# A mixture of experts on chosen rows: 23 tiles of sorted tokens in place of eight dense experts

## The chip, the core and the metric

The kernel runs on one core of a Trainium2 chip. The metric is device time in microseconds (us) of one execution. TensorE (PE) multiplies, VectorE (DVE) and ScalarE (ACT) work on the results, GpSimd (POOL) does a few small steps, and SyncE's queue (SP) starts the DMA transfers. The five run side by side and meet at semaphores.

## What is computed

Six blocks over 1024 tokens of 512 features (32 sequences of 32), each with a layer norm ahead and a residual behind it. The change touches only the last one, a mixture of experts with a shared expert beside it:

```python
logits = xf @ router_w                         # 1024 x 8
probs = jax.nn.softmax(logits, axis=-1)
topw, topi = jax.lax.top_k(probs, 2)
combine = jnp.zeros((n, E)).at[jnp.arange(n)[:, None], topi].add(topw)
h = jax.nn.silu(jnp.einsum('nd,edf->nef', xf, w1))       # w1: 8 x 512 x 512
ye = jnp.einsum('nef,efd->ned', h, w2)                   # w2: 8 x 512 x 512
routed = jnp.einsum('ne,ned->nd', combine, ye)
gate, up = (xf @ shared_gate_up) halves of 512 each
shared = sigmoid(xf @ shared_gate_w) * ((silu(gate) * up) @ shared_down)
return x + routed + shared
```

Six of a token's eight weights in `combine` are zero. The reference computes all eight experts for every token.

## The kernel before

Tokens lie on the 128 partitions, in 8 tiles (`T`) of 128 tokens; `X[:, t, :]` is the residual stream. A product needs the features on the partitions, so a tile is turned by four PE transposes first. Products run at higher than the engine's fast precision: each operand is split into a high part in the rounded format fp32r and a low remainder, and `split_product` issues three matmuls (high x high, low x high, high x low; lines 609 to 611) for each 128 x 128 by 128 x 512 block. A product of 128 tokens by a 512 x 512 matrix is thus 12 matmuls. ACT writes the high part (a copy with rounding), DVE the low part (a subtraction).

Weights come as units of 512 x 512 (1 MB). `load_unit` (SP, line 498) puts unit u into raw buffer `W[u % 2]` once DVE has split the unit that was there (`w_split`). ACT copies it to `Wh` (line 1048, waits for the load and for the last product with the unit that `Wh` held), DVE subtracts to `Wl` (line 1434), PE waits for that. `Wh`, `Wl` have two slots too.

The last block begins with `turn`: output products of the attention ahead, the norm, and the transposes of `T1` (job `t8`), with half of the first expert's hidden features between the last transposes. Then the router's rows (`rrow`), the other half (`h3`), the router's logits per token (`r6`), and on DVE `route`: softmax, the top two (`sel`), and the weights `cw`. For each of the 8 experts PE then computes hidden features of all 1024 tokens (2 groups of 512 tokens x 4 chunks, ACT applies silu) and 8 output tiles, which `weighted` (DVE, line 1716) adds to `X` with the token's weight, zero or not. After the experts come the shared gate (`sg`), up (`su`) and down (`os`). SP stores each tile of `X` when its `os` is added.

The order of PE's jobs and their PSUM banks (8) stands in `plan()`: a job takes the next bank and waits until the job that held it has been read out. ACT and DVE take the same order in program text, and each engine works its own list strictly in order.

Of the kernel before, what the change touches and what calls it, by code (L numbers as in the profile page):

```python
# [7 lines left out]
ALU = mybir.AluOpType  # L8
# [4 lines left out]
U8 = mybir.dt.uint8  # L13

P = 128
# [20 lines left out]
NTMP = 4  # L36

# [21 lines left out]
def constants():  # L59
# [6 lines left out]
    for m in range(4):  # L66
# [9 lines left out]


# [3 lines left out]
         + [f"5.w{i}.{b}" for b in range(E) for i in (1, 2)] + ["5.gate", "5.up", "5.down"])  # L81
# [38 lines left out]
def plan():  # L120
# [124 lines left out]
    turn(lambda t: J.add(("x5", t), "dve", unit="4.o"), "t8", lambda g: features(("h3", 0), "dve", "5.w1.0", g, True))  # L245
    for b in range(E):
        if b == 0:
            rows("rrow")
        for g in range(0 if b else 1, G):
            features(("h3", b), "dve", f"5.w1.{b}", g, True)  # L250
        if b == 0:
            J.add(("r6",), "dve")
        for t in range(T):
            J.add(("o6", b, t), "dve", unit=f"5.w2.{b}")
    for g in range(G):
        features(("sg",), "act", "5.gate", g)
# [7 lines left out]
def build(nc, x, ctx, ctx_t, ctx_last, mask, units, vecs, rows, scalars, small, small2, jbd, con, out):  # L264
    J = plan()

    with ExitStack() as stack:
# [19 lines left out]
        Wl = sb("Wl", [P, NW, C, D], F32R)  # L287
        B1h = nc.alloc_sbuf_tensor_at("B1h", [P, C, TOK], F32R, offset=area_at)
# [29 lines left out]
        PL = sb("PL", [P, 2, PB])  # L318
        PS = stack.enter_context(nc.psum_tensor("PS", [P, 8, 512], F32))
# [12 lines left out]
        rank_in = area(3 * 4096, 2, T, E * E)  # L332
        ident = cst[:, 0:P]
        convm = cst[:, CON["shift"][0]:CON["shift"][0] + P]

        def con_(name):
            a, n = CON[name]
            return cst[:, a:a + n]

# [17 lines left out]
        w_full = [sem(f"w_full{i}") for i in range(NW)]  # L357
# [71 lines left out]
        ring = [key for key in J.hi if key[0] in ("h1", "h3")]  # L429
# [46 lines left out]
        vrow = XN  # L476

# [12 lines left out]

        block = stack.enter_context(nc.Block())

        @block.sync
        def _(sp):
            def load_unit(u):
                if u >= NW:
                    sp.wait_ge(w_split, u - NW + 1)
                sp.dma_start(W[:, u % NW, :, :], units[u]).then_inc(w_full[u % NW], 16)
# [73 lines left out]
            for b in range(BATCH):  # L572
# [6 lines left out]
                if b >= 1:  # L579
                    v = b - 1  # L580
                    if v >= NVR:
                        sp.wait_ge(ready, J.ready["o4", v - NVR])
                    sp.dma_start(vrow[0:1, v % NVR, :], VL[v:v + 1, :]).then_inc(vrow_in[v % NVR], 16)
            v = BATCH - 1
            sp.wait_ge(ready, J.ready["o4", v - NVR])
            sp.dma_start(vrow[0:1, v % NVR, :], VL[v:v + 1, :]).then_inc(vrow_in[v % NVR], 16)
            for u in range(28, len(UNITS)):
                load_unit(u)
                if u == 29:
                    load_row(5, "wo_b")  # L590
            for t in range(T):
# [5 lines left out]
        def _(pe):  # L597
# [4 lines left out]
            def wait_unit(name):  # L602
                u = UNIT[name]
                pe.wait_ge(w_split, u + 1)
                return Wh[:, u % NW, :, :], Wl[:, u % NW, :, :]
# [21 lines left out]
            def feature_major(name, w, src, g):  # L627

                for m in range(C):
# [14 lines left out]
            def turn(product, name, first=None):  # L644
# [365 lines left out]
            turn(out5, "t8", lambda: feature_major(("h3", 0), wait_unit("5.w1.0"), T1, 0))  # L1010
            for b in range(E):
                if b == 0:
                    per_token_rows("rrow", T1, "router")
                w = wait_unit(f"5.w1.{b}")
                for g in range(0 if b else 1, G):
                    feature_major(("h3", b), w, T1, g)
                if b == 0:
                    per_token("r6", "rrow", E + 1)
                w = wait_unit(f"5.w2.{b}")
                for t in range(T):  # L1020
                    wait(("h3", b, t // TG, C - 1))
                    token_major(("o6", b, t), w, B1, t)
            for n, unit in (("sg", "5.gate"), ("su", "5.up")):
                w = wait_unit(unit)
                for g in range(G):
                    feature_major((n,), w, T1, g)
# [6 lines left out]
        def _(act):  # L1033
# [7 lines left out]
            def split_high(u):  # L1041
# [3 lines left out]
                act.wait_ge(w_full[u % NW], 16 * (u // NW + 1))  # L1045
                if u >= NW:
                    act.wait_ge(ready, J.last[UNITS[u - NW]])
                nc.scalar.copy(Wh[:, u % NW, :, :], W[:, u % NW, :, :]).then_inc(w_high, 1)  # L1048
# [231 lines left out]
            next_after("4.q")  # L1280
            for g in range(G):
# [16 lines left out]
            high_after_func(("h3", 0), ACT.Silu, None, groups=[0])  # L1298
# [4 lines left out]
            for b in range(E):  # L1303
                high_after_func(("h3", b), ACT.Silu, None, groups=range(0 if b else 1, G))
                next_after(f"5.w1.{b}")
                if b == 0:
                    act.wait_ge(bias_ready, soft["r6"])
                    nc.scalar.activation(tiny[:, 6, :], tiny[:, 6, :], ACT.Exp).then_inc(exp_ready, 1)
                    nc.scalar.activation(tiny[:, 12, 0:T], tiny[:, 12, 0:T], ACT.Exp, scale=-1.0).then_inc(exp_ready, 1)
                next_after(f"5.w2.{b}")  # L1310
# [591 lines left out]
```

## Time and profile before

| | us |
|---|---|
| median of 3 runs | 2015.12 (2014.44 to 2020.5) |
| the profiled execution | 2014.45 |
| its span, first to last instruction | 2012.7 |
| PE busy | 1825.9 (91%) |
| DVE, ACT, POOL busy | 919.2, 612.5, 109.9 |

So 1.75 us of the profiled execution lie outside its span, and it is 0.67 us under the median. A busy time of matmuls counts each from its start to its modelled end, and they overlap: the pace of a stage is read from the distance of starts, or from how often a result is taken off. Idle time of an engine matters only where the chain that ended last passes through it.

### The profile page before, as it was taken

Reading aid. Unit: us, or ns where it says so; the run is one execution under the profiler, and the core shown is the slowest. Engines: PE = TensorE matmul, PEld = TensorE weight load, DVE = VectorE, ACT = ScalarE, POOL = GpSimd, SP = SyncE. Lnnn points to the kernel's source line nnn. Section 1 sums busy time; section 2 is a strip of 40 time slices with the busy share of each in tenths; the row PEclk is TensorE's granted clock in tenths of the full one; section 3 lists DMA queues with packets and bytes.
Section 4 is the critical chain, followed back from the end, with each engine's and each line's share of the span. In section 5 each row is a group of like instructions: output and inputs, shape, how many; then the busy total and the mean of one; then the engine's idle time right before and its main releaser. Section 6 shows DMA issues by size and latency. Waiting matters only on the chain.

```text
span 2012.7 us, 39104 instructions
## 1 busy us (share of the span) xinstructions
PE 1825.9 (91%) x17620; PEld 1489.5 (74%) x17620; DVE 919.2 (46%) x1385; ACT 612.5 (30%) x1144; POOL 109.9 (5%) x111
## 2 busy tenths in 40 slices
PE   5889789998848999899999999989955999999999
PEld 3635668886647888688888888867744788888887
DVE  4414654344255655545555545555144543333323
ACT  2211343234324121234333333432411233223321
POOL 1300510000001000200000000003000100000000
PEclk9999689999959999999999999998965999999999
DMA  5395001111100111111111111110100011111101
GB/s 187 126 373 190 22 22 48 63 48 40 45 4 22 42 42 63 43 33 43 33 34 39 38 33 35 43 50 29 54 25 4 22 42 42 64 42 42 63 22 42
DMA packets 43174, 113.42 MB, mean 56 GB/s; under 512 B 4320, under 2 KB 21088, under 8 KB 36480
## 3 DMA queue, kind: packets, MB, share of 16 engines
q1 hardware_dynamic: 43008, 110.92, 16.1%
q8 instruction: 139, 2.28, 0.5%
q14 instruction: 27, 0.22, 0.0%
HBM read 108.74 MB, written 2.10 MB: 55 GB/s over the span
## 4 chain that ended last, share of the span: by engine, by line
PE 81%; issue 7%; DVE 7%; ACT 3%; POOL 1%; DMA 0%; SPq 0%; POOLq 0%; DVEq 0%; ACTq 0%
PE PS L609 23%; PE PS L610 22%; PE PS L611 22%; PE PS L837 2%; PE PS L974 2%; PE PS L943 1%; PE PS L716 1%; PE PS L737 1%; PE PS L976 1%; PE PS L851 1%; PE PS L958 1%; ACT SCP L1078 1%; DVE bns L1372 1%; PE PS L624 1%; DVE Wl L1434 1%
## 5 line engine op out<-in xcount | busy, mean ns | idle before, releaser
L609 PE MATMUL PS<-T1h,Wh 128*128 128x512 f32 x768 | 305.1, 397 | 17.0 <-DVE T1l L1448 11.9
L610 PE MATMUL PS<-T1l,Wh 128*128 128x512 f32 x768 | 303.2, 395 | 0.0
L611 PE MATMUL PS<-T1h,Wl 128*128 128x512 f32 x768 | 303.2, 395 | 0.0
L609 PE MATMUL PS<-Wh,B1h 128*128 128x512 f32 x608 | 238.7, 393 | 0.0
L611 PE MATMUL PS<-Wh,B1l 128*128 128x512 f32 x608 | 236.8, 389 | 0.0
L610 PE MATMUL PS<-Wl,B1h 128*128 128x512 f32 x608 | 236.7, 389 | 0.0
L1048 ACT CAST Wh<-W 128x2048 fp32r<-128x2048 f32 x51 | 97.3, 1908 | 287.1 <-PE PS L611 276.5
L609 PEld LDWEIGHTS PS<-T1h,Wh 128*128 128x128 f32 x768 | 147.3, 192 | 49.5 <-DVE T1l L1448 13.0
L1434 DVE TENSOR_TENSOR Wl<-W,Wh 128x2048 fp32r<-128x2048 f32 x51 | 116.9, 2291 | 146.3 <-ACT Wh L1048 146.3
L610 PEld LDWEIGHTS PS<-T1l,Wh 128*128 128x128 f32 x768 | 147.2, 192 | 30.6
L611 PEld LDWEIGHTS PS<-T1h,Wl 128*128 128x128 f32 x768 | 146.7, 191 | 31.2
L1448 DVE TENSOR_TENSOR B1l<-SCP,B1h 128x512 fp32r<-128x512 f32 x112 | 76.3, 691 | 191.1 <-ACT B1h L1105 184.4
L1716 DVE SCALAR_TENSOR_TENSOR X<-PS,cw,X 128x512 f32<-128x512 f32 x136 | 100.7, 749 | 110.5 <-PE PS L611 109.2
L609 PE MATMUL PS<-CTh,Wh 128*128 128x256 f32 x512 | 148.0, 289 | 0.6 <-ACT SCP L1236 0.6
L610 PE MATMUL PS<-CTl,Wh 128*128 128x256 f32 x512 | 144.6, 282 | 0.0
L611 PE MATMUL PS<-CTh,Wl 128*128 128x256 f32 x512 | 144.5, 282 | 0.0
L611 PEld LDWEIGHTS PS<-Wh,B1l 128*128 128x128 f32 x608 | 114.1, 188 | 24.1
L609 PEld LDWEIGHTS PS<-Wh,B1h 128*128 128x128 f32 x608 | 114.2, 188 | 23.5 <-DVE X L1716 0.4
L610 PEld LDWEIGHTS PS<-Wl,B1h 128*128 128x128 f32 x608 | 114.2, 188 | 23.1
L1326 POOL TENSOR_TENSOR rs<-ve,half 128x1 f32<-128x1 f32 (+1 forms) x64 | 50.2, 785 | 1425.2 <-DVE ve L1387 1096.6
L1767 DVE COPY pool_area<-PS 128x512 f32<-128x512 f32 x64 | 44.3, 692 | 165.7 <-PE PS L611 165.7
L609 PE MATMUL PS<-Wh,CTh 128*128 128x512 f32 x256 | 103.4, 404 | 0.0
(243 smaller groups left out, 3006.3 us busy)
## 6 DMA issues: line engine op xcount, KB each, us to landing
W<-units_dram SPq DMA_DIRECT2D x51, 1024.0 KB, 4.8
pool_area<-ctx_t_dram SPq DMA_DIRECT2D x32, 512.0 KB, 4.1
T1f<-ctx_dram SPq DMA_DIRECT2D x25, 512.0 KB, 6.4
H<-ctx_t_dram SPq DMA_DIRECT2D x15, 516.0 KB, 7.9
T1f<-ctx_t_dram SPq DMA_DIRECT2D x12, 516.0 KB, 7.7
pool_area<-ctx_dram SPq DMA_DIRECT2D x7, 512.0 KB, 6.1
pool_area<-ctx_t_dram SPq DMA_DIRECT2D x5, 516.0 KB, 8.7
X<-x_dram SPq DMA_DIRECT2D x8, 256.0 KB, 4.9
```

The costliest lines, as they stand in the source:

```text
L609: nc.tensor.matmul(out_, a[0], b[0], start=first, stop=False)
L610: nc.tensor.matmul(out_, a[0], b[1], start=False, stop=False)
L611: return nc.tensor.matmul(out_, a[1], b[0], start=False, stop=last)
L624: mm = nc.tensor.transpose(o_[:, c * P:(c + 1) * P], src(t)[:, c * P:(c + 1) * P], ident)
L837: mm = nc.tensor.matmul(bk[js, hl, hb * SEQ:(hb + 1) * SEQ], a[hs, hb, ts], k[hs, hb, ts], start=(i == 0), stop=(i == len(pairs) - 1))
L974: nc.tensor.matmul(out_, Vb[v % 2][:, k, hs], PT4[v % 2][:, k, ps], start=(k == 0), stop=False)
L1048: nc.scalar.copy(Wh[:, u % NW, :, :], W[:, u % NW, :, :]).then_inc(w_high, 1)
L1326: nc.gpsimd.tensor_tensor(rs[:, t, 0:n], ve[:, t, 0:n], half[:, 0:n], ALU.pow).then_inc(power_ready, 1)
L1434: nc.vector.tensor_tensor(Wl[:, u % NW, :, :], W[:, u % NW, :, :], Wh[:, u % NW, :, :].bitcast(F32), ALU.subtract).then_inc(w_split, 1)
L1448: nc.vector.tensor_tensor(lo, src, hi.bitcast(F32), ALU.subtract).then_inc(dve_drained, 1)
L1716: nc.vector.scalar_tensor_tensor(X[:, t, :], banks(key), cw[:, t, e:e + 1], X[:, t, :], ALU.mult, ALU.add).then_inc(dve_drained, 1)
L1767: nc.vector.tensor_copy(Vb[b % 2][:, k, :], banks(("v4", b, k))).then_inc(dve_drained, 1)
```

## The change

The eight dense experts go. Each token's row is copied, once for each of its two experts, to a place in DRAM where rows of one expert stand together, padded to whole tiles of 128: at most (2048 + 8 x 127) / 128, that is 23 tiles (`NT`), and always all 23 are computed. The steps are these.

- The shared gate takes the place of the first expert's features in and behind `turn`; the shared up product follows the router, ahead of all experts. The norm `n8` now writes `H`, which keeps the normed rows.
- PE sums `sel` over tokens with constant matrices (job `pos`, 16 small matmuls); DVE makes of that the place of each row (`idx`), the expert of each tile (`eid`), and the two weights of a token (`slot_w`).
- 23 stores on SP, within the attention over the context, clear the DRAM area `xs_dram`. POOL scatters `H` there with 16 indirect DMAs of 128 rows.
- For each tile SP reads its expert's number into a register (TENSOR_LOAD) and loads that expert's `w1` and `w2` (1 MB each): 46 loads instead of 16. For the tiles, weights have four slots, two of them in memory that `T1` and the gate's features leave.
- For each tile PE transposes the rows (`xt`), multiplies by `w1` (`m1`), transposes the hidden rows (`mt`) and multiplies by `w2` (`m2`); ACT applies silu and copies `m2` to `YS`, SP stores it to `ys_dram`.
- After the last store POOL gathers each token's two rows with 16 indirect DMAs, and DVE adds them to `X` with their weights. The product `os` follows `m2` on PE directly.

```diff
-    turn(lambda t: J.add(("x5", t), "dve", unit="4.o"), "t8", lambda g: features(("h3", 0), "dve", "5.w1.0", g, True))
-    for b in range(E):
...
+    turn(lambda t: J.add(("x5", t), "dve", unit="4.o"), "t8", lambda g: features(("sg",), "act", "5.gate", g))
+    rows("rrow")
+    for m in range(C):
+        J.add(("sg", 1, m), "act", unit="5.gate")
+        if m == 0:
             J.add(("r6",), "dve")
+    J.add(("pos",), "dve")
     for g in range(G):
         features(("su",), "dve", "5.up", g, True)
+    J.add(("xt", 0), "dve", split=True)
+    for i in range(NT + 1):
+        if i < NT:
+            J.add(("m1", i), "act", unit=f"6.w1.{i}")
+        if i + 1 < NT:
+            J.add(("xt", i + 1), "dve", split=True)
+        if i >= 1:
+            J.add(("m2", i - 1), "act", unit=f"6.w2.{i - 1}")
+        if i < NT:
+            J.add(("mt", i), "dve", split=True)
...
             def load_unit(u):
+                if before_in_slot(u) is not None:
+                    sp.wait_ge(w_split, before_in_slot(u) + 1)
+                elif u >= TILE0:
+                    sp.wait_ge(tmp_ready, tmps["su", G - 1, C - 1])
...
+                    e = sp.value_load(eid[0:1, int(i):int(i) + 1], min_val=0, max_val=E - 1)
+                    src = experts[bass.ds(e, 1), int(w[1]) - 1].rearrange("e p c d -> (e p) c d")
+                sp.dma_start(raw(u), src).then_inc(w_full[slot(u)], 16)
...
+            sp.wait_ge(eid_ready, 1)
+            for k in range(NW6):
+                load_unit(TILE0 + k)
+            sp.wait_ge(scattered, 16 * TOP * T)
+            for i in range(NXS):
+                load_tile(i)
...
+            transpose_in(0)
+            for i in range(NT + 1):
+                if i < NT:
+                    wait(("xt", i))
+                    tile_product(("m1", i), f"6.w1.{i}", (XTh, XTl), i)
+                if i + 1 < NT:
+                    transpose_in(i + 1)
+                if i >= 1:
+                    wait(("mt", i - 1))
+                    tile_product(("m2", i - 1), f"6.w2.{i - 1}", (HTh, HTl), i - 1)
+                if i < NT:
+                    wait(("m1", i))
+                    transpose_rows(("mt", i), HS[:, i % NHS, :])
...
+            pool.wait_ge(zeroed, 16 * NT)
+            pool.wait_ge(idx_ready, 1)
...
+                    nc.gpsimd.indirect_dma_start(rows_in, bass.IndirectOffsetOnAxis(idx[:, k, t:t + 1], 0),
+                                                 H[:, t, :], None).then_inc(scattered, 16)
...
+            for n in range(TOP * T):
+                if n >= T:
+                    pool.wait_ge(gather_used, n - T + 1)
+                nc.gpsimd.indirect_dma_start(H[:, n % T, :], None, rows_out,
+                                             bass.IndirectOffsetOnAxis(idx[:, n % TOP, n // TOP:n // TOP + 1], 0)).then_inc(gathered[n % T], 16)
...
+                    nc.vector.scalar_tensor_tensor(X[:, t, :], H[:, n % T, :], slot_w[k][:, t:t + 1], X[:, t, :],
+                                                   ALU.mult, ALU.add).then_inc(gather_used, 1)
```

On ACT, an expert before stood as sixteen steps of features, then the weights of both its units (its last features and the two copies):

```order
L1099 ACTIVATE SCP<-PS 128x512 [waits dve_drained,ready]
L1105 CAST B1h<-SCP 128x512 [waits act_step]
L1099 ACTIVATE SCP<-PS 128x512 [waits dve_drained,ready]
L1105 CAST B1h<-SCP 128x512 [waits act_step] x2
L1048 CAST Wh<-W 128x2048 [waits ready,w_full0]
L1048 CAST Wh<-W 128x2048 [waits ready,w_full1]
```

Now a tile in the middle of the 23 has six steps (silu, high part of the next tile's rows, a unit, `m2` to `YS`, high part of the hidden rows, a unit), and the next tile's six follow:

```order
L1520 ACTIVATE pool_area<-PS 128x512 [waits ready]
L1514 CAST XTh<-PS 128x512 [waits ready]
L1239 CAST Wh<-W 128x2048 [waits ready,w_full1]
L1528 COPY pool_area<-PS 128x512 [waits ys_out1,ready]
L1514 CAST HTh<-PS 128x512 [waits ready]
L1239 CAST W6h<-pool_area 128x2048 [waits ready,w_full2]
```

A weight copy now comes once in three ACT steps, and it stands ahead of steps that PE waits for.

On SP, from the end of the attention over the context to the last store, before:

```order
L586 DMA XN<-SCP 1x16x32 [waits ready]
L498 DMA W<-units_dram 128x2048 [waits w_split] x2
L504 DMA row<-rows_dram 128x512 [waits bias_added]
L498 DMA W<-units_dram 128x2048 [waits w_split] x21
L593 DMA out_dram<-X 128x512 [waits dve_drained] x8
```

Now, one tile in the middle (rows of a later tile, a unit, the store of a result, a unit):

```order
L717 DMA pool_area<-xs_dram 128x512 [waits ready]
L610 TENSOR_LOAD eid [waits w_split]
L610 ISA x2
L612 ISA
L612 DMA W<-units_dram 128x2048
L722 DMA ys_dram<-pool_area 128x512 [waits act_drained]
L610 TENSOR_LOAD eid [waits w_split]
L610 ISA x2
L612 ISA
L612 DMA pool_area<-units_dram 128x2048
```

Where one load of a unit stood alone, each now has a register load and three register steps ahead of it, and loads and stores of rows lie between.

On POOL the program before ended with the small powers of the norm `n8`; now the scatter and the gather stand behind them:

```order
L1539 TENSOR_TENSOR rs<-ve,half 128x1 [waits base_ready] x8
L1575 DMA xs_dram<-H,idx 2944x512 [waits idx_ready,zeroed]
L1575 DMA xs_dram<-H,idx 2944x512 x15
L1583 DMA H<-ys_dram,idx 128x512 [waits ys_out2,ys_out1,ys_out0]
L1583 DMA H<-ys_dram,idx 128x512 x7
L1583 DMA H<-ys_dram,idx 128x512 [waits gather_used] x8
```

POOL issued no DMA before; it issues 32 now.

## Rows read from the trace of the kernel before

**Rows 1.** The page: the span, and the chain that ended last by engine.

```profile
span 2012.7 us, 39104 instructions
PE 81%; issue 7%; DVE 7%; ACT 3%; POOL 1%; DMA 0%; SPq 0%; POOLq 0%; DVEq 0%; ACTq 0%
```

**Rows 2.** Stretches: length, busy us by engine (instructions), granted clock, DMA share, GB/s.

```profile
1617.40:1987.70 370.30, 370.30 (x1636) 306.64 (x1635) 138.60 (x168) 106.93 (x151) 0.00 (x0) 1.00 0.13 43
1987.70:2012.70 25.00, 21.75 (x96) 17.66 (x95) 7.99 (x11) 0.62 (x1) 0.00 (x0) 0.98 0.22 84
```

**Rows 3.** Timeline of DVE in an expert: start, us, line; output tiles added to X.

```profile
1669.56 0.75 DVE L1716 SCALAR_TENSOR_TENSOR X<-PS,cw,X 128x512 f32<-128x512 f32 x1 [1.14 <-PE PS L611]
1672.28 0.75 DVE L1716 SCALAR_TENSOR_TENSOR X<-PS,cw,X 128x512 f32<-128x512 f32 x1 [1.97 <-PE PS L611]
```

**Rows 4.** Timeline of DVE, the last instruction.

```profile
2009.49 0.75 DVE L1716 SCALAR_TENSOR_TENSOR X<-PS,cw,X 128x512 f32<-128x512 f32 x1 [1.97 <-PE PS L611]
```

**Rows 5.** Landing of the 8 stores of a tile (256 KB) to out_dram.

```profile
DMA to landing us min/median/max: 2.0/2.0/2.0
```

**Rows 6.** PE at and behind its wait for the last transposed tile: stretch, then timeline.

```profile
1598.60:1602.60 4.00, 3.94 (x10) 3.18 (x11) 2.30 (x2) 0.78 (x1) 0.00 (x0) 0.57 0.00 0
...
1594.78 1.03 PE L624 MATMUL PS<-cst,XN 128*128 128x128 f32 x8
1598.66 0.78 PE L609 MATMUL PS<-T1h,smh 128*128 128x512 f32 x1 [2.85 <-DVE T1l L1448]
...
1599.66 0.63 PE L611 MATMUL PS<-T1h,sml_low 128*128 128x512 f32 x1
1600.09 0.63 PE L609 MATMUL PS<-T1h,smh 128*128 128x512 f32 x1
```

**Rows 7.** Timeline of ACT where its steps stand back to back.

```profile
1595.47 1.13 ACT L1105 CAST B1h<-SCP 128x512 fp32r<-128x512 f32 x2
1596.50 1.07 ACT L1068 CAST T1h<-PS 128x512 fp32r<-128x512 f32 x2
1597.46 1.92 ACT L1048 CAST Wh<-W 128x2048 fp32r<-128x2048 f32 x1
```

**Rows 8.** The raw weight buffer W, whole run: ns min/median/max, and landing.

```profile
L498 SPq DMA_DIRECT2D W<-units_dram x51: 327/328/580, 5.8 to 1928.2; - x51
L1048 ACT CAST Wh<-W x51: 1885/1911/1933, 12.7 to 1966.5; 128x2048 fp32r<-128x2048 f32 x51
L1434 DVE TENSOR_TENSOR Wl<-W,Wh x51: 2276/2293/2293, 20.8 to 1968.4; 128x2048 fp32r<-128x2048 f32 x51
DMA to landing us min/median/max: 4.6/4.8/11.6
```

**Rows 9.** Timeline of DVE, two low parts of transposed tiles.

```profile
1597.33 1.28 DVE L1448 TENSOR_TENSOR T1l<-PS,T1h 128x512 fp32r<-128x512 f32 x2
```

**Rows 10.** Stretches in the first attention, which streams context from DRAM.

```profile
100.00:160.00 60.00, 52.09 (x299) 21.20 (x299) 10.97 (x37) 10.84 (x33) 0.00 (x0) 0.97 0.99 377
110.00:120.00 10.00, 8.57 (x50) 3.48 (x50) 1.95 (x7) 2.14 (x6) 0.00 (x0) 1.00 1.04 399
140.00:150.00 10.00, 8.57 (x56) 3.73 (x53) 1.71 (x7) 2.11 (x6) 0.00 (x0) 1.00 0.99 366
```

**Rows 11.** Timelines of PE, ACT and DVE around the router.

```profile
1616.89 0.66 PE L674 MATMUL PS<-cst,XN 9*128 9x9 f32 x8
1620.45 1.28 ACT L1308 ACT_TABLE_LOAD   x1
1622.67 0.16 DVE L1688 COPY tiny<-PS 128x8 f32<-128x8 f32 x1
1627.12 0.22 DVE L1706 TENSOR_REDUCE tiny<-tiny 128x8 f32<-128x64 f32 x1
1628.33 0.20 DVE L1826 RECIPROCAL cw<-tiny 128x8 f32<-128x8 f32 x1
```

**Rows 12.** Groups of POOL, whole run: count, busy us, mean ns.

```profile
L1326 POOL TENSOR_TENSOR rs<-ve,half 128x1 f32<-128x1 f32 (+1 forms) x64 | 50.2, 785 | 1425.2 <-DVE ve L1387 1096.6 <-DVE ve L1384 294.0 <-DVE ve L1379 34.6
L1334 POOL TENSOR_TENSOR X<-X,row 128x512 f32<-128x512 f32 x32 | 40.7, 1307 | 0.0
```

**Rows 13.** Waits of SP's queue, whole run: us in total, times, longest us.

```profile
SPq L583 <- PE PS L976: 412.3, 29, 24.4
```

More of the change, by code:

```diff
@@ L80, with tile_order @@
          + ["3.q", "3.k", "3.v", "3.o", "4.q", "4.k", "4.v", "4.o"]
-         + [f"5.w{i}.{b}" for b in range(E) for i in (1, 2)] + ["5.gate", "5.up", "5.down"])
+         + ["5.gate", "5.up"])
+TILE0 = len(UNITS)
+def tile_order():
+    order = [("w1", 0)]
+    for i in range(1, NT):
+        order += [("w1", i), ("w2", i - 1)]
+    return order + [("w2", NT - 1)]
+UNITS += [f"6.{w}.{i}" for w, i in tile_order()] + ["5.down"]
+DOWN_ROW = TILE0
+EXPERT_ROW = TILE0 + 1
 UNIT = {name: i for i, name in enumerate(UNITS)}
@@ L261, in plan, with build @@
     return J
-def build(nc, x, ctx, ctx_t, ctx_last, mask, units, vecs, rows, scalars, small, small2, jbd, con, out):
+def build(nc, x, ctx, ctx_t, ctx_last, mask, units, vecs, rows, scalars, small, small2, jbd, con, dis, xs_dram, ys_dram, out):
     J = plan()
@@ L642, in token_major, with turn @@
                 mm.then_inc(ready, 1)
[L644 removed]
+            def turn(product, name, first=None, xn=xn):
                 for t in range(T):
@@ new lines, in _ @@
+            pe.wait_ge(sel_ready, 1)
+            pe.wait_ge(dis_in, 16)
+            wait_banks(("pos",))
+            at = banks(("pos",))[:, 0:T * E]
+            n_of = banks(("pos",))[:, T * E:T * E + E]
+            sel = tiny[:, 5, :]
+            nc.tensor.matmul(at, d_("earlier"), sel, start=True, stop=False)
+            for t in range(T - 1):
+                nc.tensor.matmul(at[:, (t + 1) * E:].rearrange("p (t e) -> p t e", e=E), d_("ones"),
+                                 bc(sel[:, t * E:(t + 1) * E].unsqueeze(1), P, T - 1 - t, E), start=False, stop=t == T - 2)
@@ new lines, in _, with transpose_rows @@
+            for t in range(T):
+                mm = nc.tensor.matmul(n_of, d_("ones"), sel[:, t * E:(t + 1) * E], start=t == 0, stop=t == T - 1)
+            mm.then_inc(ready, 1)
+            w = wait_unit("5.up")
+            for g in range(G):
+                feature_major(("su",), w, T1, g)
+            def transpose_rows(key, src):
+                wait_banks(key)
+                for c in range(C):
+                    mm = nc.tensor.transpose(banks(key)[:, c * P:(c + 1) * P], src[:, c * P:(c + 1) * P], ident)
+                mm.then_inc(ready, 1)
@@ L1832, in _ @@
-            next_after("5.gate")
+            route("r6", E + 1, False)
+            te = lambda row: tiny[:, row, :].rearrange("p (t e) -> p t e", e=E)
+            sel, place, over, one = te(5), te(2), te(3), te(7)
+            tiles, first_tile, end_tile = (tiny[:, 4, i * E:(i + 1) * E] for i in range(3))
+            last_slot, both, first_slot = (tiny[:, 8, i * T:(i + 1) * T] for i in range(3))
+            slot_w = [tiny[:, 9, k * T:(k + 1) * T] for k in range(TOP)]
+            dve.wait_ge(dis_in, 16)
@@ new lines, in _ @@
+            dve.wait_ge(ready, J.ready["pos",])
+            at = banks(("pos",))[:, 0:T * E].rearrange("p (t e) -> p t e", e=E)
+            n_of = banks(("pos",))[:, T * E:T * E + E]
+            link(nc.vector.tensor_tensor(over, bc(n_of.unsqueeze(2), P, E, T), bc(d_("full").unsqueeze(1), P, E, T), ALU.is_gt))
+            link(nc.vector.reduce_sum(tiles, over, AX_X))
+            link(nc.vector.tensor_tensor(over, bc(tiles.unsqueeze(1), P, E, E),
+                                         con_("before").rearrange("p (e f) -> p e f", f=E), ALU.mult))
@@ new lines, in _ @@
+            link(nc.vector.reduce_sum(first_tile, over, AX_X))
+            nc.vector.scalar_tensor_tensor(place, bc(first_tile.unsqueeze(1), P, T, E), float(P), at,
+                                           ALU.mult, ALU.add).then_inc(dve_drained, 1)
+            dve.wait_ge(dve_drained, J.drain["pos",][1])
+            link(nc.vector.scalar_tensor_tensor(place, place, 1.0, sel, ALU.add, ALU.mult))
+            step(nc.vector.reduce_max(last_slot, place, AX_X))
+            link(nc.vector.reduce_sum(both, place, AX_X))
@@ new lines, in _ @@
+            step(nc.vector.tensor_tensor(first_slot, both, last_slot, ALU.subtract))
+            step(nc.vector.tensor_scalar(idx[:, 1, :], last_slot, 1.0, None, ALU.subtract))
+            fence()
+            nc.vector.tensor_scalar(idx[:, 0, :], first_slot, 1.0, None, ALU.subtract).then_inc(idx_ready, 1)
+            link(nc.vector.tensor_tensor(end_tile, tiles, first_tile, ALU.add))
+            past = rank_in[0:1, 1, :, :].rearrange("p t n -> p (t n)")[:, 0:NT * E].rearrange("p (i e) -> p i e", e=E)
```

279 lines of the change are left out of this document (207 added, 72 removed).

## The prediction

> **What bounds the kernel now.** I read the page first, then the stretches of the last block, then timelines inside it. The chain that ended last is PE for 81% [rows 1]. The stretch from the first output product of the experts to the last shared product shows PE busy in all of its 370.3 us at the full clock, with DVE and ACT at about a third and the DMA engines at 13% [rows 2]. So matrix work is what this block costs, and everything else has room. The pace of that work is read off DVE: two output tiles are taken off 2.72 us apart [rows 3], which is 12 matmuls at 0.227 us. A unit over all 1024 tokens is 8 such products, 21.8 us, and the 16 expert units are 16 x 21.8 = 348 us. The end follows 3.2 us behind the start of the last addition, at 2009.49 [rows 1, 4]: 0.75 us, an issue, 2.0 us of landing [rows 5].
>
> **What is removed and what PE gets.** 348 us of PE go. The 23 tiles bring 46 products of 2.72 us and 46 times four transposes. Eight transposes take 1.03 us [rows 6], so four some 0.45 with the pipeline. A tile is 2 x 2.72 + 2 x 0.45 = 6.35 us of PE, 146 us in all. If PE alone set the pace, the block would lose 200 us. The question is what a tile costs the others.
>
> **A tile on each engine.** ACT: two weight copies at 1.92, four steps of about 0.52 (two casts in 1.13 and the next 1.03 later [rows 7]): 5.9 us, and some waits. DVE: two weight remainders at 2.29 [rows 8] and two low parts at about 0.62 (two in 1.28 [rows 9]): 5.8 us. The DMA engines: two units of 1.049 MB, 0.262 MB of rows in, 0.262 MB out, 2.62 MB. The trace has one place where they are full, the first attention: 377 GB/s over 60 us, and 366 to 399 in single stretches of 10 us [rows 10]. At 399 a tile is 6.6 us, at 366 7.2. So four engines need 5.8 to 7.2 us, and the DMA engines, which were at 13%, become the longest. I take 7.2, the slowest full stretch, because stores mix with loads here and a loop that passes through four engines seldom runs at the best rate of one.
>
> Does the loop of a weight slot hold that? A slot is free when DVE has split its unit; then SP reads the expert's number, issues (0.33), the unit lands (4.8 alone [rows 8], more in a crowd), ACT copies (1.92), DVE subtracts (2.29). Four slots serve two tiles, so the loop may take 14.4 us. Copy, subtraction and issue are 4.6; 9.8 us remain for the register load, landing and queueing. With two units in flight at 366 GB/s a landing is 2 x 1.05 / 0.366 = 5.7 us plus some fixed time. A register load of SP is not in this trace. Its lower end is nothing, its upper end 2.0 us, what the shortest round trip to DRAM takes [rows 5]; I take 1.0, and at either end the loop closes. SP itself: two register loads, four issues, some 3.3 us per tile at my value and 5.3 at the upper end.
>
> Tile phase: the first tile has no `m2` ahead (2.72 + 0.45, silu 0.7, 0.45, 4.3 us), then 22 tiles at 7.2, 158.4, then the last `m2` with the wait for its transposed rows, 4.1: **166.8 us**.
>
> **Up to the first tile.** I place the new order on the clock of the trace. The shared gate takes the place of the first expert's features on PE, so its last product ends where those ended, at 1617.5, since `r6` (0.66 us [rows 11]) only moves ahead of three of its products. ACT applies one function to the gate where it had two steps before. `route` starts on DVE at about 1609.3 in place of 1622.67; `sel` is there by 1613.5 and hidden. The rest of `route` waits for ACT's exponential, which stands behind the last silu of the gate (1618.1) and a table load of 1.28 us [rows 11]: 1619.7. Four steps of DVE (1.0 us, 1627.12 to 1628.13 before [rows 11]) end at 1620.7. PE's 16 small matmuls cost 1.3 us by the eight of `r6` (0.66); I take 2.0, until 1619.5. Eleven small DVE steps at 0.25 make `idx` at 1623.5; seven to eight more make the weights of a token. These steps run while PE does the shared up product (1619.5 to 1641.3), and PE needs no result of them.
>
> The scatter is 16 indirect DMAs on POOL, and POOL issued none before. Call the time of one c. It can't be under an issue of SP, 0.33 [rows 8]; POOL's shortest steps take 0.785, one that passes over a whole tile 1.31 [rows 12]. Issue and landing of a 256 KB store one after the other are 2.33 [rows 5, 8], the upper end. I take **1.4**, by the whole tile. The rows are in DRAM at 1623.5 + 22.4 + 2.3 = 1648.2.
>
> This is hidden in part: the loads of units 2 and 3 go to memory that holds the gate's features, so they wait for the last shared up product in `SCP` (1642.2), and SP works in order. They are issued by 1645.0 and land about 1650; ACT copies four units behind the shared features (1643.2 to 1653.4), DVE's subtraction ends 1655.7, and only then come the low rows of tile 0: the first tile product starts at **1656.4**. The rows would be there at c up to 1.6. PE has stood for 15.1 us, and after a wait of 2.85 us the trace shows the granted clock at 0.57 for 4 us (mostly the lower of the two levels, 1.2 GHz against 2.4), with matmuls 0.43 us apart [rows 6]: eight matmuls at twice the pace cost 1.7 us; I add 2.0.
>
> Small and hidden: the 23 clearing stores, one issue each, stand on SP behind the small transfer that waits for PE in the attention over the context, 14 us each time (412.3 us in 29) [rows 13], and the context's next load is needed a whole sequence later. If that cover were gone, 23 issues of 0.33 would be 7.6 us. The constant that is stored is made by one POOL step between two norms.
>
> **The tail.** The last `m2` ends at 1656.4 + 2.0 + 166.8 = 1825.2. PE then does the shared down product (21.8 us) while the last rows go round: copy 0.8, issue and landing 2.5, 16 gathers at 1.4 (22.4), the last landing 2.3, two DVE additions 1.6, the store 2.6. Sum **32.2 us**, where the trace before has 25.0 [rows 2]. The end is 1857.4; with 1.75 us outside the span, and 0.67 from the profiled execution to the median, **1860 us**. Against 2015.12 that is 155 us less: 348 removed, 167 for the tiles, 15 + 2 for the wait and the clock ahead, 7 in the tail, 2 for `pos`.
>
> **What the Trainium skill would make of the unknowns.** No GpSimd DMA is in this trace, and c above rests on neighbours. The Trainium skill, DMA: Bandwidth & Descriptors, section "Anatomy of one DMA — SWDGE (gpsimd) path", fits such a DMA as 2.0 us plus its bytes at 436 GB/s, 2.6 us for 256 KB; an estimate from that page with all 16 strictly one behind the other gives about 1895 us.
>
> **Rivals.**
> - *Slow gathers, one behind the other.* c = 2.33, the upper end. The first tile is late by 16 x (2.33 - 1.6) = 12 and the tail by 16 x (2.33 - 1.4) = 15: 1887. For it: POOL's steps are the slowest of the trace. Against: the eight stores of a tile land in 2.0 us each without holding up the next issue.
> - *The weight loop instead of the DMA rate.* SP's register loads are long or the landings are, and a tile takes 9 us: 22 x 1.8 = 40 more, 1900. It decides once register load and landing together pass 9.8 us. For it: landings up to 11.6 us at the start of the program, where many transfers queue [rows 8]. Against: the 4.8 us that half of them take.
> - *The clock.* PE waits for a load in every tile, the clock falls each time as in [rows 6], and products run at 0.43 us per matmul: 2 x 5.1 + 1.8 = 12 us a tile, 22 x 4.8 = 106 more, 1966. Against: the first attention waits for its loads too, PE is busy 52 of 60 us, and the granted clock is 0.97 [rows 10]. The Trainium skill, TensorE: Matmul & The Clock Gate, "HAM oscillation — how this bites in real kernels", describes just such a loop of products and DMA waits that runs throttled; by that page it would be this rival, and the rows of the first attention speak against it for short waits.
> - *Slower than before.* POOL writes the address of each of 128 rows as a step of its own. Beyond c = 1.6 both scatter and gather are open, so 32c - 49 us are added; at 161 us, c = 6.5 or 51 ns a row, the kernel would be slower by 0.3%. Against it: POOL's pass over a whole tile, 512 elements in each of the 128 rows, takes 1.31 us [rows 12].
> - *It doesn't do what it says*, if the tiles run at the pace of the dense experts: 14.5 us a tile would eat everything. That needs one unit in flight at a time, against four slots.
>
> **How the numbers follow.** The forecast, 1840 to 1885: 0.55. Faster than 1840 (tiles at 6.6 us, c near 0.8): 0.05. Gathers one behind the other: 0.12. Weight loop: 0.13. Clock: 0.08. Slower than before: 0.04; the rest (0.03) lies between 1930 and the time before. The range from 1838 to 1930 leaves out the clock, the slower case, the rest and a little below. A measurement of this kernel can tell about 0.3% (6 us) from no change; all cases but the last two are faster by far more: faster 0.95, same 0.01, slower 0.04.
>
> **What would show it.** In the profile after: the first products of two tiles about 7.2 us apart with the DMA share near 1 in that stretch and PE near 0.88; PE standing about 15 us ahead of the first tile, ended by a low part of DVE; GpSimd's DMAs about 1.4 us apart; 32 us from the last `m2` to the end, with DVE waiting for gathers. I am wrong if the DMA share stays well under 0.9 in the tiles (then a loop sets the pace), if the clock there is below 0.9, or if POOL's 16 scatters end after 1650.

## The result and the profile after

The changed kernel takes 1885.38 us, the median of four runs (1880.95 to 1886.76). The kernel before takes 2015.68 us in the same comparison. The ratio is 0.9347, with a 95% interval of 0.9328 to 0.9366. The forecast of 1860 us was 25 us too low; the time lies inside its range of 1838 to 1930, and just above the band of 1840 to 1885 to which it gave the chance of 0.55. The profiled execution took 1885.22 us, of which 1883.4 is its span.

The page of the kernel after, span and chain, answers to [rows 1]. DMA now has a share in the chain of work that ended last. The load of token rows (`pool_area<-xs_dram`) is its longest entry that isn't a product.

```profile
span 1883.4 us, 37877 instructions
...
PE 74%; DVE 8%; issue 8%; DMA 5%; ACT 3%; POOL 2%; SPq 0%; DVEq 0%; POOLq 0%; ACTq 0%
```

A stretch of 100 us within the tiles answers to [rows 2]. Its columns are length, busy us by engine (instructions), granted clock, DMA share and GB/s. PE was busy in all of the stretch before, at clock 1.00. Now it is busy in 85%, at 0.90, and the DMA engines are not full.

```profile
1690.00:1790.00 100.00, 85.44 (x373) 67.99 (x373) 69.11 (x47) 67.77 (x70) 0.00 (x0) 0.90 0.88 311
```

The group of the silu on ACT, one for each of the 23 tiles, gives the pace: (1843.2 - 1661.2) / 22 = 8.27 us a tile, where 7.2 was forecast. This mean takes in the first distance, 4.9 us, which has no second product in it; behind it a tile takes 8.43 us.

```profile
L1520 ACT ACTIVATE pool_area<-PS x23: 597/598/601, 1661.2 to 1843.2; 128x512 f32<-128x512 f32 x23
```

It is not an even pace. The silus start at 1691.17, 1697.60, 1707.80, 1714.23, 1725.18 and so on: 6.4 us, then 10.2 to 11.6, in turn. In each long tile PE waits for rows, as PE's waits from 1640 us on show (us in total, times, longest). One of the 12 is the wait ahead of the first tile, 11.0 us; the other eleven share 25.7 us, 2.3 each.

```profile
PE PS L1187 <- DMA pool_area<-xs_dram: 36.7, 12, 11.0
PE PS L758 <- DVE XTl L1679: 3.1, 2, 2.5
```

PE's timeline behind one of these waits shows the second loss. The first matmuls of the second product start 0.32, 0.23 and 0.28 us apart, the next ones 0.43 us, as in [rows 6]; the granted clock from 1699.56 to 1704.39 is 0.65 (much of it at the lower level, 1.2 GHz). The second product takes 4.4 us, from 1699.97 to the transposes at 1704.39. The product behind it takes 2.9, so the loss is some 1.5 us.

```profile
1699.56 0.66 PE L1187 MATMUL PS<-cst,pool_area 128*128 128x128 f32 x4 [2.00 <-DMA pool_area<-xs_dram]
1699.97 0.48 PE L758 MATMUL PS<-W6h,HTh 128*128 128x512 f32 x1
...
1700.52 0.48 PE L760 MATMUL PS<-W6h,HTl 128*128 128x512 f32 x1
1700.80 0.63 PE L758 MATMUL PS<-W6h,HTh 128*128 128x512 f32 x1
...
1704.39 0.60 PE L1187 MATMUL PS<-cst,pool_area 128*128 128x128 f32 x4
```

**Where the rows are late.** The chain shows the load that this wait ended on: issued at 1694.28, landed 5.23 us later.

```profile
1694.28 5.23 DMA pool_area<-xs_dram
1699.51 0.04 issue
1699.56 0.66 PE PS L1187 x4
```

From there the timelines of ACT and DVE are followed. ACT copies the second product out at 1704.59, casts, and makes the high part of a unit in `W6h`. DVE's remainder of that unit frees the raw buffer at 1709.80.

```profile
1704.59 0.59 ACT L1528 COPY pool_area<-PS 128x512 f32<-128x512 f32 x1 [1.95 <-PE PS L760]
1705.07 0.59 ACT L1514 CAST HTh<-PS 128x512 fp32r<-128x512 f32 x1
1705.55 1.92 ACT L1239 CAST W6h<-pool_area 128x2048 fp32r<-128x2048 f32 x1
...
1707.51 2.29 DVE L1666 TENSOR_TENSOR W6l<-pool_area,W6h 128x2048 fp32r<-128x2048 f32 x1 [1.12 <-ACT W6h L1239]
```

SP's queue then loads the next unit into that buffer, and behind it stands the row load of the tile two further on:

```profile
1706.09 0.43 SPq L722 DMA_DIRECT2D ys_dram<-pool_area  x1
1710.54 0.34 SPq L612 DMA_DIRECT2D pool_area<-units_dram  x1
1710.92 0.43 SPq L717 DMA_DIRECT2D pool_area<-xs_dram  x1
```

So a loop is closed, from row load to row load, 1694.28 to 1710.92: 5.3 us until PE starts, 5.0 of transposes and second product, 2.9 on ACT, 2.3 on DVE, 1.1 on SP, 16.6 us in all. With three row buffers it carries two tiles. SP's own waits between 1660 and 1850 us agree (us in total, times, longest): 107.7 us for weight buffers that DVE has still to split, 1.5 us for a row buffer.

```profile
SPq L610 <- DVE Wl L1666: 66.2, 20, 10.0
SPq L610 <- DVE W6l L1666: 41.5, 18, 3.3
...
SPq L717 <- PE PS L1187: 1.5, 4, 0.6
```

### The profile page after: what moved, and what is told of

It reads as the page before. It is cut to its first block, busy times and chain, and to the rows that moved or that the text cites. A ratio compares the mean times of both kernels' runs of the same rounds, so it can differ in the third digit from the quotient of the medians.

```text
span 1883.4 us, 37877 instructions
## 1 busy us (share of the span) xinstructions
PE 1650.8 (88%) x16852; PEld 1337.6 (71%) x16852; DVE 944.4 (50%) x1370; ACT 646.0 (34%) x1138; POOL 143.2 (8%) x144
## 4 chain that ended last, share of the span: by engine, by line
PE 74%; DVE 8%; issue 8%; DMA 5%; ACT 3%; POOL 2%; SPq 0%; DVEq 0%; POOLq 0%; ACTq 0%
PE PS L758 20%; PE PS L759 19%; PE PS L760 19%; DMA pool_area<-xs_dram 3%; PE PS L986 2%; PE PS L1123 2%; PE PS L1092 2%; PE PS L865 1%; PE PS L1125 1%; PE PS L886 1%; PE PS L1000 1%; PE PS L1107 1%; DVE bns L1601 1%; PE PS L1187 1%; PE PS L773 1%
## 5 line engine op out<-in xcount | busy, mean ns | idle before, releaser
L758 PE MATMUL PS<-T1h,Wh 128*128 128x512 f32 x512 | 205.5, 401 | 17.0 <-DVE T1l L1679 11.9
L759 PE MATMUL PS<-T1l,Wh 128*128 128x512 f32 x512 | 203.3, 397 | 0.0
L760 PE MATMUL PS<-T1h,Wl 128*128 128x512 f32 x512 | 203.1, 397 | 0.0
L758 PEld LDWEIGHTS PS<-T1h,Wh 128*128 128x128 f32 x512 | 99.0, 193 | 39.2 <-DVE T1l L1679 13.0
L758 PE MATMUL PS<-Wh,B1h 128*128 128x512 f32 x320 | 126.6, 396 | 0.0
L760 PE MATMUL PS<-Wh,B1l 128*128 128x512 f32 x320 | 124.7, 390 | 0.0
L759 PE MATMUL PS<-Wl,B1h 128*128 128x512 f32 x320 | 124.6, 389 | 0.0
L759 PEld LDWEIGHTS PS<-T1l,Wh 128*128 128x128 f32 x512 | 99.0, 193 | 20.5
L760 PE MATMUL PS<-Wh,CTl 128*128 128x512 f32 x256 | 100.2, 391 | 0.0
L759 PE MATMUL PS<-Wl,CTh 128*128 128x512 f32 x256 | 100.1, 391 | 0.0
L759 PEld LDWEIGHTS PS<-CTl,Wh 128*128 128x128 f32 x512 | 98.0, 191 | 0.0
L760 PEld LDWEIGHTS PS<-CTh,Wl 128*128 128x128 f32 x512 | 97.9, 191 | 0.0
```

The source lines that it names most:

```text
L758: nc.tensor.matmul(out_, a[0], b[0], start=first, stop=False)
L759: nc.tensor.matmul(out_, a[0], b[1], start=False, stop=False)
L760: return nc.tensor.matmul(out_, a[1], b[0], start=False, stop=last)
```

## The experiments

Two theories stood at the start, and a third beside them. A: the loop above sets the pace, since the row load stands behind waits for weight buffers in SP's order. B: the bytes of a tile set the pace, as the forecast had it. C: SP's weight loads with their register loads set it. The table has the medians, the pace of the silus (the mean of all 22 distances, the short first one included), and readings of the stretch from 1690 to 1790 us. A run reaches the scatter 1615.3 to 1623.7 us after its start, although no edit touches what lies ahead of it. The pace is therefore the cleaner number.

| kernel | us, median (runs) | us a tile | clock | GB/s | row landing, us |
|---|---|---|---|---|---|
| changed kernel | 1885.38 (4) | 8.27 | 0.90 | 311 | 5.6 |
| row load half a tile earlier | 1861.52 (4) | 7.40 | 0.98 | 344 | 8.3 |
| six row buffers | 1842.18 (4) | 6.36 | 1.00 | 407 | 8.0, 8.1 |
| four row buffers | 1840.87 (4) | 6.49 | 1.00 | 400 | 8.4, 8.5 |
| two row buffers | 2055.40 (2) | 16.28 | 0.69 | 158 | 5.6 |
| no later rows | 1846.19 (2) | 6.46 | 1.00 | 357 | none |
| rows on POOL's queue | 1846.62 (4) | 6.66 | 1.00 | 382 | 7.0 |
| ten products in the waits | 1884.58 (2) | 8.46 | 0.97 | 290 | 6.6 |
| five products in the waits | 1885.05 (4) | 8.36 | 0.96 | 304 | 6.7 |
| constant experts | 1876.19 (1) | 7.92 | 0.96 | 326 | 6.0 |
| register loads twice | 1897.73 (4) | 9.00 | 0.88 | 289 | 6.1 |

**The row load one wait earlier.** Buffers and bytes are the same.

```diff
                 if i >= 1:
-                    load_tile(i + NXS - 1)
                     if TILE0 + 2 * i + 7 < len(UNITS):
                         load_unit(TILE0 + 2 * i + 7)
                     store_tile(i - 1)
+                load_tile(i + NXS)
                 if TILE0 + 2 * i + 8 < len(UNITS):
```

> The edit: in SP's loop the load of a tile's rows is issued one wait for a weight buffer earlier (ahead of the second weight load of a tile, not ahead of the first of the next), with the same three row buffers. Theory A (the rows come late because their load stands behind waits for weight buffers in SP's order, and the clock falls behind each of TensorE's waits for them): the 2.3 us waits for rows shrink or go, a tile takes 6.5 to 7.2 us in place of a mean of 8.3, and the time is 1850 to 1865 us. Theory B (the tiles move as many bytes as the transfers can carry): nothing changes, 1880 to 1888. Theory C (SP's weight loads with their register load are the loop that sets the pace): nothing changes or a little slower, 1880 to 1890.

Measured: 1861.52 us, ratio to before 0.9242 (0.9226 to 0.9257), 24 us faster than the changed kernel. The pace of 7.40 is a little above what A allowed. B and C fall: the same bytes moved at 344 GB/s instead of 311. PE's waits for rows did not go, but they got shorter; without the first, 18.3 us in 16, 1.1 us each. With these waits the clock of the stretch is 0.98. PE's waits from 1640 us on, and the stretch:

```profile
PE PS L1187 <- DMA pool_area<-xs_dram: 29.0, 17, 10.7
...
1690.00:1790.00 100.00, 88.08 (x421) 69.58 (x420) 76.05 (x53) 76.94 (x79) 0.00 (x0) 0.98 0.96 344
```

**Six row buffers.** The order is the same.

```diff
-NXS, NHS, NYS = 3, 2, 3
+NXS, NHS, NYS = 6, 2, 3
...
+            return A3t[:, s, :] if s < NXA else SCP[:, s - NXA, :]
...
+            sp.wait_ge(dve_drained, J.drain["su", G - 1, C - 1][1])
+            for i in range(NXA, NXS):
+                load_tile(i)
```

> The edit: six row buffers in place of three (the other three lie in room that the attention no longer needs), so that a tile's rows are issued three tiles earlier than they were; SP's order is otherwise the same. Theory A (rows late): TensorE's waits for rows go away altogether, a tile takes 6.5 to 7.0 us, 1850 to 1860 us in all, and the granted clock in the tiles is near 1.0. Theory B (bytes per us): the same bytes, so 1880 to 1888, with the waits moved to the weights. Theory C (weight loop on SP): the same, 1880 to 1888.

Measured: 1842.18 us, ratio 0.9152 (0.9131 to 0.9173), below the range of A. The waits for rows are gone but for the first. PE's waits from 1640 us on, the stretch, and the group of the silu read:

```profile
PE PS L1195 <- DMA pool_area<-xs_dram: 10.1, 1, 10.1
...
1690.00:1790.00 100.00, 100.00 (x502) 82.31 (x500) 89.97 (x63) 90.71 (x94) 0.00 (x0) 1.00 1.01 407
...
L1528 ACT ACTIVATE pool_area<-PS x23: 597/598/601, 1659.5 to 1799.4; 128x512 f32<-128x512 f32 x23
```

PE is busy in all of the 100 us at clock 1.00, at 6.36 us a tile in the mean and 6.43 behind the first. The same bytes go at 407 GB/s beside it, so theory B, which had them fixed at the old pace, is refuted. The DMA share reads 1.01 here too; that PE and not the transfers sets this pace is shown by the run without later rows, below, where a tenth of the bytes is gone and the pace is no faster.

**Two row buffers.** The suspected cause is enlarged.

```diff
-NXS, NHS, NYS = 3, 2, 3
+NXS, NHS, NYS = 2, 2, 3
```

> The edit: two row buffers in place of three, so that each load of rows is issued one tile later; bytes and weight loads are the same. Theory A: the wait for rows comes at every tile and not at every second one, 9 to 11 us a tile, 1905 to 1945 us in all. Theory B: no change, 1880 to 1888, since the bytes are the same. Theory C: no change either.

Measured: 2055.35 and 2055.45 us, slower than the kernel before by 2.0% (interval 1.8 to 2.2%). The direction was A's, the size was not: A expected 1905 to 1945. I had only lengthened the wait. With one tile in the loop each tile costs the whole loop, and the chain shows it closed, step by step (a line is start, us, what):

```profile
1749.79 5.54 DMA pool_area<-xs_dram
1755.33 0.04 issue
1755.37 1.12 PE PS L1187 x4
1756.49 0.43 PE PS L758
...
1760.69 0.46 ACT pool_area L1528
1761.15 0.02 issue
1761.17 0.59 ACT HTh L1514
1761.76 1.81 ACT Wh L1239
1763.58 0.02 issue
1763.60 2.30 DVE Wl L1666
...
1766.63 0.34 SPq L612
1766.97 0.04 issue
1767.01 5.74 DMA pool_area<-xs_dram
```

The mean of the silus is 16.28 us a tile. From row load to row load the loop takes 17.2 us here, for one tile. In the changed kernel the row loads that the chain passes behind 1694.28 and 1710.92 are these, so the loop takes 16.6 to 17.6 us there, for two tiles. Both are the same loop.

```profile
1728.31 5.43 DMA pool_area<-xs_dram
...
1745.15 6.21 DMA pool_area<-xs_dram
...
1762.79 5.53 DMA pool_area<-xs_dram
```

**No later rows.** The 20 row loads are left out.

```diff
-                if i < NT:
-                    if i >= NXS:
-                        sp.wait_ge(ready, J.ready["xt", i - NXS])
+                if i < NXS:
...
-                pe.wait_ge(xs_in[i % NXS], 16 * (i // NXS + 1))
+                pe.wait_ge(xs_in[i % NXS], 16)
```

> What it leaves out: rows are loaded for the first three tiles alone, and the other 20 tiles work on the rows that lie in the buffers, so that their outputs are other numbers. Gone are 20 row loads of 0.26 MB each of some 2.6 MB a tile, and with them every wait for rows. Theory A: a tile takes TensorE's own 6.4 to 7.0 us, 1848 to 1860 us. Theory B: the transfers have 10 per cent less to carry, so a tile goes from 8.3 to about 7.5 us, 1864 to 1872, with waits for weights in place of those for rows. Theory C: no change of the pace, 1880 or more.

Measured: 1846.19 us, 2 us under the range of A, at 6.46 us a tile, the pace that A expected. It is no faster than six buffers with all rows loaded, though the transfers carry 357 GB/s in place of 407. So the row loads cost nothing by their bytes.

**Four row buffers.** This is a test of the loop by number: three tiles in some 17 us would be 5.7 us a tile, under PE's own 6.4. The edit is that of six buffers with one extra buffer.

> The edit: four row buffers in place of three; SP's order is as in the changed kernel. The loop theory, with the sizes read so far: from the issue of a tile's rows through their landing, TensorE's transposes, its second product, ScalarE's copies, VectorE's remainder and SP's next issue takes 16.3 us, and it carries one tile less than there are row buffers (16.28 us a tile with two buffers, 8.27 with three). With four it would be 5.4 us a tile, below TensorE's own 6.4, so TensorE sets the pace: 6.4 to 6.6 us a tile, 1840 to 1852 us, as with six. The rival, that depth only evens out landings that vary, gives something between three and six buffers: 1855 to 1870 us.

Measured: 1840.87 us, ratio 0.9130 (0.9111 to 0.9148), 6.49 us a tile, as the loop theory had it. One buffer of 256 KB more goes with 44.5 us less; 39.2 us lie between the first silu and the last of the profiled executions (182.0 us with three buffers, 142.8 with four), and the rest isn't shown to come of the buffer. It is the fastest kernel of the study, beside that with six.

```profile
1690.00:1790.00 100.00, 99.30 (x491) 80.78 (x490) 87.41 (x62) 86.72 (x91) 0.00 (x0) 1.00 1.01 400
```

**Rows on POOL's queue.** Three buffers stay; the row loads leave SP's order.

```diff
-                    load_tile(i + NXS - 1)
...
+            for i in range(NXS, NT):
+                pool.wait_ge(ready, J.ready["xt", i - NXS])
+                nc.gpsimd.dma_start(XS[:, i % NXS, :], xs_dram[i]).then_inc(xp_in[i % NXS], 16)
...
```

> The edit: still three row buffers, but the rows of tiles 3 to 22 are loaded from GpSimd's queue, which has nothing else to do among the tiles and waits only for the buffer to be read by the transposes. If the loss is SP's order (the row load waits behind weight loads whose buffer must first be split), three buffers are enough: issue and landing of 6 to 8 us fit into the two tiles that lie ahead, 6.4 to 6.7 us a tile, 1840 to 1855 us. If three buffers are too few whatever the queue, nothing changes: 1875 to 1890 us.

Measured: 1846.62 us, ratio 0.9161 (0.9145 to 0.9177), 6.66 us a tile, no wait for rows but the first. The rows land no sooner after their issue (7.0 us, against 5.6 in the changed kernel); they are issued sooner. Three buffers are thus enough if the row load waits for nothing but its own buffer. The cause is the order, and more buffers are one cure for it.

**Products in the waits.** What the fall of the clock costs by itself was tried twice, with ten and with five added products ahead of every second transpose of rows. Nothing reads what they compute.

```diff
+                if i >= 4 and i % 2 == 0:
+                    wait_banks(("xt", i))
+                    for _ in range(10):
+                        nc.tensor.matmul(banks(("xt", i)), XTh[:, (i - 1) % 2, 0:P], XTh[:, (i - 1) % 2, :], start=True, stop=True)
```

> The edit: in the changed kernel, ahead of each of the ten transposes of rows that TensorE waits long for (tiles 4, 6, to 22), ten products of 128x512 whose result is not used are put on TensorE, 2.3 us at the full clock, about the length of the wait. They delay nothing if the rows come when they came. Theory A (the wait drops the clock, and that costs 1.6 us in the second product behind it, on the loop that paces the tiles): granted clock near 1.0 in the tiles, the pair of tiles falls from 16.5 to about 15 us, 1865 to 1875 us. If the fall of the clock is not on the loop, or does not come from the wait: no change, 1880 to 1888 us, or more if the added products themselves delay.

> The edit: as the run with ten added products ahead of every second transpose of rows, but with five (1.15 us), since the ten, at 2.27 us, ran past the arrival of the rows in places and were themselves a delay of 2.3 us in every second tile. If the fall of the clock in the second product (1.6 us in each pair of tiles) is part of the loop that paces the tiles, the five keep the clock up and delay nothing: 15 to 15.5 us for a pair, 1865 to 1874 us. If the clock falls behind the remaining 1.2 us of wait as before, or its fall is not on the loop: 1880 to 1890 us.

Measured: 1884.58 and 1885.05 us. The stretch of the second (five products) and its landings (count, KB each, median us) read:

```profile
1690.00:1790.00 100.00, 88.28 (x408) 70.39 (x406) 68.33 (x48) 68.97 (x71) 0.00 (x0) 0.96 0.88 304
...
W<-units_dram SPq DMA_DIRECT2D x12, 1024.0 KB, 6.3
pool_area<-units_dram SPq DMA_DIRECT2D x11, 1024.0 KB, 6.6
pool_area<-xs_dram SPq DMA_DIRECT2D x11, 256.0 KB, 6.7
```

The clock rises from 0.90 to 0.96, which fits falls that come from PE's waits. The time does not move, and the 11 to 20 us that I expected of the clock did not appear. The landings are longer: rows 6.7 us where they took 5.6, units 6.3 to 6.6 where they took 5.4. That can take back 1.1 of the 1.5 us of a second product at full clock. The products may also have delayed PE themselves: in five of the ten places the transposes follow the five products without a wait for rows, as at 1732.05, since the waits had moved to other tiles (16 in place of 12). Why the landings lengthen, and what the clock costs by itself, these runs don't show. The run with ten products is a weaker test, since the products ran past the arrival of the rows in places, and one tile of its profile took 15 us.

**Register loads, removed and doubled.**

```diff
-                    e = sp.value_load(eid[0:1, int(i):int(i) + 1], min_val=0, max_val=E - 1)
-                    src = experts[bass.ds(e, 1), int(w[1]) - 1].rearrange("e p c d -> (e p) c d")
+                    src = experts[int(i) * E // NT, int(w[1]) - 1]
```

> What it changes of the computation: the expert of a tile is a constant number in the program and not read from the router's result, so that most tiles take the wrong weights. The work is the same, but SP's register loads and register steps ahead of each weight load are gone (about 0.7 us each, 46 of them). If the register loads only delay the issue on the loop, twice for a pair of tiles: 1.4 us less for a pair, 1865 to 1878 us. Theory C (the weight loop with its register load sets the pace by itself): 7.2 us or less a tile and no waits for rows, 1860 or less. If they are hidden: no change, 1880 to 1888 us.

The other way, the line `e = sp.value_load(...)` stands twice.

> The edit: in the changed kernel, each register load of an expert's number, with its register steps, stands twice, 46 more of them at 0.4 to 0.5 us. If they lie on the loop that paces the tiles, twice for each pair: 0.9 us more for a pair of tiles, about 10 us in all, 1892 to 1898 us (their removal gave 9 us less in a single run). If they are hidden: 1882 to 1888 us. Theory C (they set the pace by themselves): more than 1900 us.

Measured: 1876.19 us without them (a single run) and 1897.73 us with twice as many (ratio to before 0.9393, 0.9364 to 0.9421). Both lie within what was expected of register loads that are on the loop, though one of the four doubled runs took 1887.96 us. The pace goes from 7.92 through 8.27 to 9.00 us a tile. This points to the loads being a term of the loop, whose size a single run and a spread of 12 us leave open. They are not its cause: without them PE still waits for rows, 34.1 us in 15 waits.

## Why the prediction was right, and where it was off

The trace after ends at 1883.4 us, where the prediction's steps ended at 1857.4. The 26.0 us between them are told apart by its own steps. That the time came within the range is in part luck: the mechanism that the forecast gave for the tiles was not the one that held.

- **What bounds the block, and what is removed: right.** PE's own tile was forecast at 6.35 us. With six buffers, where nothing else holds it, a tile takes 6.43 behind the first (6.36 in the mean that takes in the short first distance).
- **Up to the first tile: right to 0.4 us.** The scatter starts at 1623.65 (forecast 1623.5). Its DMAs start 1.26 to 1.49 us apart, 1.31 in the mean, where I had taken 1.4 from a POOL step over a whole tile [rows 12]. PE's first product starts at 1656.83 (forecast 1656.4), behind the low rows of tile 0. The path is the forecast one: the last of the four first units lands, ACT copies it, DVE's subtraction ends at 1656.17, and the low rows follow. The rows came later than forecast (their loads are issued at 1650.38, where 1648.2 was taken for their being in DRAM), but not too late for this path. The 0.4 us are in part luck, since the other runs reach their first silu 1.3 to 6.6 us earlier. Timelines of POOL, DVE and PE:

```profile
1625.14 0.97 POOL L1575 DMA_INDIRECT xs_dram<-H,idx  x1 [0.31 <-issue]
1626.41 0.96 POOL L1575 DMA_INDIRECT xs_dram<-H,idx  x1 [0.30 <-issue]
...
1656.09 0.68 DVE L1679 TENSOR_TENSOR XTl<-PS,XTh 128x512 fp32r<-128x512 f32 x1
...
1656.83 0.80 PE L758 MATMUL PS<-Wh,XTh 128*128 128x512 f32 x1 [2.52 <-DVE XTl L1679]
```

- **The tiles: the step that failed.** From the first product to the end of the last `m2`, at 1850.65, there are 193.8 us, where 166.8 and 2.0 for the clock were forecast: 25.0 too few. The term is 22 x 7.2. It was mis-sized in two ways that partly cancel. Its reason was the DMA rate of the first attention, 366 to 399 GB/s [rows 10]. That did not bind: with six buffers 407 GB/s are reached at PE's own pace, and the same part of the kernel takes 152.3 us (1654.53 to 1806.87), 16.5 less than forecast. The loop that holds the changed kernel costs 41.5 us above that, and the forecast had nothing for it. The question "does a loop hold that?" was put to the weight slot alone. That loop closes, as it was worked out. The row buffers have a loop of their own, since the row load stands between two weight loads in SP's order. It was in the rows of the order ahead of the prediction, and I counted its bytes and not its place.
- **The tail: right to 0.6 us, with two terms off that cancel.** From 1850.65 to the end are 32.75 us, against 32.2. The gathers start 1.25 to 1.6 us apart, 20.5 us from the first to the last, where 22.4 stood in the sum; the last takes 4.6 us to land, where 2.3 stood. They end on DVE as forecast; the last addition answers to [rows 4]:

```profile
1854.23 0.98 POOL L1583 DMA_INDIRECT H<-ys_dram,idx  x1 [209.82 <-DMA ys_dram<-pool_area]
1855.52 0.96 POOL L1583 DMA_INDIRECT H<-ys_dram,idx  x1 [0.30 <-issue]
...
1880.24 0.75 DVE L1951 SCALAR_TENSOR_TENSOR X<-PS,cw,X 128x512 f32<-128x512 f32 x1
```

- **The rivals.** "Slow gathers" came nearest in its time, 1887 us, by a cause that did not occur. "Weight loop" came nearest in the pace, 9 us a tile, and had the right kind of cause, a loop through SP. But its condition was not met: a landing of 5.4 and 0.74 us from the end of DVE's remainder (1709.80) to the issue (1710.54) are 6.1 us of the 9.8 at which it would decide. Its landing of 11.6 us was also read wrongly: it belongs to one of two loads issued at 171.5 and 172.0 us; the two loads at the start of the program took 6.9 to 8.9. "The clock" was half there: waits in every second tile and 0.90, not in every tile. The Trainium skill, TensorE: Matmul & The Clock Gate, "HAM oscillation — how this bites in real kernels", describes this picture of waits and slow products. The trace agrees with the picture; the runs with products in the waits don't let the time be put down to it. "Slow gathers" and "slower than before" fell with the 1.31 us. By the Trainium skill, DMA: Bandwidth & Descriptors, "Anatomy of one DMA — SWDGE (gpsimd) path", 16 such DMAs strictly one behind the other would, as an estimate, start 2.6 us apart. The scatters start 1.3 us apart here, the gathers 1.4, although a gather lands in 4.7 us, so several are under way at once. In "Slower than before" the open terms add up to 32c - 48 and not 32c - 49; nothing hangs on it.
- **The signs named for an error.** "The DMA share stays well under 0.9 in the tiles, then a loop sets the pace": it is 0.80 over the whole of the tiles and 0.88 in the stretch from 1690 to 1790 us, and a loop does. "The clock below 0.9": it is 0.91 over the whole, 0.90 in that stretch. "The scatters end after 1650": the last starts at 1643.3, and the first load that waits for its landing is issued at 1650.38, so this is at the edge.

```profile
1653.00:1852.00 199.00, 168.33 (x742) 133.96 (x743) 130.73 (x91) 130.70 (x137) 0.00 (x0) 0.91 0.80 284
```

## What to carry to other kernels

A load that is issued in program order comes as early as the waits ahead of it on its queue allow, not as early as its buffer is free. For every load of a pipelined stage, follow the loop from its issue through its readers back to the wait that stands in front of its next issue, and divide by the buffers that lie ahead; do it for the small loads too. Here a loop of some 17 us over two tiles set the pace; one more buffer of 256 KB brought the time down by 44.5 us, another queue by 38.8.

## What the runs showed that I had not expected

- The DMA engines carried 407 GB/s over 100 us with a tile's loads, weights and stores mixed, more than the 377 of the first attention [rows 10]. Their share reads 1.01 there, and a 1 MB load lands in 7.6 us instead of 5.4; PE does not notice.
- PE's waits of 1.1 us left the granted clock at 0.98 in the stretch, waits of 2.4 us in every second tile brought it to 0.90, and 9 us in each tile to 0.69.
- Five products put into every second wait raised the clock of the stretch from 0.90 to 0.96, and the time stayed. They can themselves delay PE, so what the clock costs alone stays open.
- A 256 KB load of rows from POOL's queue landed in 7.0 us, where the same load from SP's queue took 8.0 us or more at a similar pace.
- Programs that are equal up to the scatter reached it up to 8 us apart, at 1615.3 to 1623.7 us.
